# Attention steps that project V ahead of the column sums, with ScalarE and VectorE in that order and the gate spread out

## The edit

On TensorE the V projection of step n-2 is put in front of the column sums of the same step. ScalarE's order after the exponentials becomes: high parts of Q and K, first half of the probabilities of step n-1, copy of the sums of n-2, high part of the probabilities of n-1, high part of the values of n-2. VectorE adds the probabilities of n-1 before it scales the values of n-2. For steps 62 and 63 VectorE, and no longer GpSimd, subtracts the high part of the values. Of the gate, the two halves of a group go to two successive steps; the steps at which they are done change too, and the residual follows the product by two steps, at the latest in iteration 66. No arithmetic operation is added or left out.

```diff
--- before.py
+++ after.py
@@ -1289,6 +1289,7 @@
 QUADS = 4
 STEPS = 64
 MIXED_BY = 58
+LATE = 62
 RECENT = 4
 
 
@@ -1367,7 +1368,7 @@
     tanh_ok, gf_ok, prod_ok, pool_sum, dve_sum = (sem(n) for n in ("tanh_ok", "gf_ok", "prod_ok", "pool_sum", "dve_sum"))
     x2_dma, out_stored = t["x2_dma"], sem("out_stored")
     tiles = lambda z, g, h: z[:, 4 * g + 2 * h:4 * g + 2 * h + 2].rearrange("p t d -> p (t d)")
-    gate_step = (51, 55, 59, 61)
+    gate_step, product_step = (50, 53, 57, 61), (55, 59, 64, 67)
     block = ctx.enter_context(nc.Block())
 
     def real(n):
@@ -1423,7 +1424,7 @@
 
         pool.memset(ones[:].bitcast(F32), 1.0).then_inc(ones_ok, 1)
         for n in range(STEPS + 3):
-            if real(n - 3):
+            if real(n - 3) and n - 3 < LATE:
                 values_lo(real(n - 3))
             for m in range(gathers_by(n - 1), gathers_by(n)):
                 gather(m)
@@ -1433,10 +1434,9 @@
             if n == 54:
                 pool.wait_ge(x2_dma, 16 * 9)
             for g in range(3):
-                if n == 56 + 4 * g:
-                    residual(g, 0)
-                if n == 57 + 4 * g:
-                    residual(g, 1)
+                for h in range(2):
+                    if n == min(product_step[g] + 2 + h, STEPS + 2):
+                        residual(g, h)
 
     @block.tensor
     def _(pe):
@@ -1501,8 +1501,8 @@
                 queries(real(n))
                 keys(real(n))
             if real(n - 2):
+                values(real(n - 2))
                 column_sums(real(n - 2))
-                values(real(n - 2))
             if real(n - 3):
                 out_proj(real(n - 3))
             if real(n):
@@ -1571,14 +1571,14 @@
             if real(n):
                 queries_hi(real(n))
                 keys_hi(real(n))
+            if real(n - 1):
+                first_probs(real(n - 1))
             if real(n - 2):
                 copy_sums(real(n - 2))
             if real(n - 1):
-                first_probs(real(n - 1))
+                probs_hi(real(n - 1))
             if real(n - 2):
                 values_hi(real(n - 2))
-            if real(n - 1):
-                probs_hi(real(n - 1))
             for head in range(4, NH):
                 if split_step(head) == n:
                     weights_hi(head)
@@ -1636,10 +1636,14 @@
                                              first[:, 256 * b:256 * b + 256], ALU.mult, ALU.add)
             m.then_inc(probs_ok, 1)
 
-        def gate(g):
-            for h in range(2):
-                dve.wait_ge(tanh_ok, 2 * g + h + 1)
-                dve.scalar_tensor_tensor(tiles(f, g, h), th[:, h], 1.0, tiles(f, g, h), ALU.add, ALU.mult).then_inc(gf_ok, 1)
+        def last_values_lo(s):
+            dve.wait_ge(vshi_ok, s.n + 1)
+            dve.wait_ge(vslo_ok, s.n)
+            dve.tensor_tensor(vslo[:, s.n % 2], vs[:], vshi[:, s.n % 2].bitcast(F32), ALU.subtract).then_inc(vslo_ok, 1)
+
+        def gate(g, h):
+            dve.wait_ge(tanh_ok, 2 * g + h + 1)
+            dve.scalar_tensor_tensor(tiles(f, g, h), th[:, h], 1.0, tiles(f, g, h), ALU.add, ALU.mult).then_inc(gf_ok, 1)
 
         def product(g, h):
             dve.wait_ge(acc_ok, 12 + g + 1)
@@ -1647,7 +1651,7 @@
             dve.scalar_tensor_tensor(tiles(f, g, h), tiles(f, g, h), 0.5, tiles(s1, g, h), ALU.mult, ALU.mult).then_inc(prod_ok, 1)
 
         first_weights_lo(0)
-        for n in range(STEPS + 4):
+        for n in range(STEPS + 5):
             if real(n - 1):
                 row_max(real(n - 1))
             if real(n - 2):
@@ -1661,16 +1665,18 @@
             if real(n):
                 queries_lo(real(n))
                 keys_lo(real(n))
+            if real(n - 1):
+                add_probs(real(n - 1))
             if real(n - 2):
                 scale_values(real(n - 2))
-            if real(n - 1):
-                add_probs(real(n - 1))
+                if n - 2 >= LATE:
+                    last_values_lo(real(n - 2))
             for g in range(4):
-                if n == gate_step[g] + 1:
-                    gate(g)
-                if n == 55 + 4 * g:
-                    product(g, 0)
-                    product(g, 1)
+                for h in range(2):
+                    if n == gate_step[g] + 1 + h:
+                        gate(g, h)
+                    if n == product_step[g] + h:
+                        product(g, h)
         dve.wait_ge(x2_dma, 16 * 9)
         for h in range(2):
             dve.wait_ge(prod_ok, 6 + h + 1)
```

## The computation

```python
x = L0_attn_x                                   # (8, 256, 256)
...                                             # layer 0: causal attention * silu(Hadamard ffn)
xn = layernorm(x)
# L1 attention: 16 heads of 128
scores = einsum('bhqd,bhkd->bhqk', q, k) / sqrt(128)
probs = softmax(scores, axis=-1)
values = einsum('bhqk,bhkd->bhkd', probs, v)    # v times the column sums of probs
s = einsum('bsf,fh->bsh', values, w_o)
# L1 ffn: mixture of experts, 8 of 32, and a shared expert
g = silu(moe(xn))
x = x + s * g
```

## Baseline

| what | before |
|---|---|
| time, median of 3 runs | 1347.29 us (1346.51 to 1348.14) |
| the profiled execution, its time | 1344.51 us |
| its span | 1342.7 us |
| TensorE matmul busy | 1199.9 us (89%) |
| VectorE busy | 939.0 us (70%) |
| ScalarE busy | 773.4 us (58%) |
| GpSimd busy | 607.7 us (45%) |
| mean granted TensorE clock | 0.964 |
| first and last row maximum of the last attention | 830.9 us and 1321.1 us |

### Profiler output for the unedited kernel

The page is one execution under the profiler, slowest core; times in us unless marked ns, Lnnn a source line. Parts: engine busy times, 40 slices in busy tenths (PEclk is TensorE's granted clock), DMA queues, the critical chain, the costliest instruction groups (busy, mean ns, idle before and its releaser), DMA issues. The chain is left out here.

```text
span 1342.7 us, 27082 instructions
## 1 busy us (share of the span) xinstructions
PE 1199.9 (89%) x8306; PEld 1089.2 (81%) x8307; DVE 939.0 (70%) x2167; ACT 773.4 (58%) x2225; POOL 607.7 (45%) x485
## 2 busy tenths in 40 slices
PE   1599999999999469799999996999999999999995
PEld 0499999999999347699999985888887888888885
DVE  6366666666766488577777774777778767777776
ACT  2265655656656226444444443777777777777773
POOL 6111111111111224466666653677667767776622
PEclk9799999999999679799999998999999999999998
DMA  5220220220220670366566685433233332222200
GB/s 193 79 62 20 86 83 21 71 87 25 61 87 9 218 284 0 124 179 179 178 176 175 180 149 128 123 56 63 40 59 60 59 43 33 41 40 40 48 17 32
DMA packets 96854, 121.12 MB, mean 90 GB/s; under 512 B 14336, under 2 KB 84608, under 8 KB 96768
## 3 DMA queue, kind: packets, MB, share of 16 engines
q1 hardware_dynamic: 68592, 77.59, 17.5%
q0 software_dynamic: 26112, 40.39, 17.2%
q10 hardware_dynamic: 2064, 2.10, 0.4%
HBM read 84.12 MB, written 35.91 MB: 89 GB/s over the span
## 5 line engine op out<-in xcount | busy, mean ns | idle before, releaser
L1417 POOL DMA_INDIRECT x<-y_scratch,slots x128 | 205.5, 1606 | 30.9 <-issue 28.4
L1198 POOL DMA_INDIRECT xg<-xn_scratch,ids x160 | 153.0, 956 | 106.9 <-DVE hid_r L1263 93.2
L583 POOL TENSOR_TENSOR hlo<-hid,hhi 128x256 fp32r<-128x256 f32 x64 | 47.2, 738 | 338.3 <-ACT hhi L394 338.3
L1220 PE MATMUL psGr<-xT,wgu 128*128 128x128 f32 x1280 | 172.3, 278 | 3.5 <-issue 2.5
L1220 PEld LDWEIGHTS psGr<-xT,wgu 128*128 128x128 f32 x1280 | 157.0, 193 | 5.3 <-issue 3.2
L1412 POOL TENSOR_TENSOR vals_lo<-vals,vals_hi 128x512 fp32r<-128x512 f32 x64 | 99.8, 1559 | 100.6 <-ACT vals_hi L1551 100.6
L1525 ACT ACTIVATE e<-psS,negmax 128x256 f32<-128x256 f32 x256 | 117.8, 472 | 44.2 <-DVE negmax L1597 44.2
L377 ACT ACTIVATE e<-psS,negmax 128x128 f32<-128x128 f32 x128 | 47.1, 368 | 161.1 <-DVE negmax L488 157.3
L1597 DVE TENSOR_REDUCE negmax<-psS 128x2 f32<-128x512 f32 x128 | 87.7, 690 | 34.9 <-PE psS L694 33.3
L1240 ACT ACTIVATE xT<-psXr 128x256 f32<-128x256 f32 x160 | 61.5, 384 | 70.9 <-PE psXr L1211 70.3
L1229 PE MATMUL psDr<-expert_w,hid_r 128*128 x320 | 97.1, 385 | 0.5 <-DVE hid_r L1263 0.5
(11 more groups left out here) (274 smaller groups left out, 4280.3 us busy)
## 6 DMA issues: line engine op xcount, KB each, us to landing
y_scratch<-y SPq DMA_DIRECT2D x160, 128.0 KB
expert_w<-in_experts SPq DMA_DIRECT2D x4, 3072.0 KB, 24.3
scratch_or_raw<-in_heads SPq DMA_DIRECT2D x16, 512.0 KB, 3.6
q_stack<-qk_scratch SPq DMA_DIRECT2D x96, 64.0 KB, 2.4
k_stack<-qk_scratch SPq DMA_DIRECT2D x96, 64.0 KB, 2.3
qk_scratch<-qch SPq DMA_DIRECT2D x8, 512.0 KB, 2.9
qk_scratch<-kch SPq DMA_DIRECT2D x8, 512.0 KB, 3.2
xg<-xn_scratch,ids POOLq DMA_INDIRECT x160, 3.1
```

What stands on the lines that cost most here:

```text
L1198: pool.indirect_dma_start(xg[:, n % RING], None, routed["xn_dram"], bass.IndirectOffsetOnAxis(ap=ids[:, n:n + 1], axis=0)).then_inc(gather ...
L1220: m = pe.matmul(psG[b.k % 2][:, P * j:P * (j + 1)], wgu[:, b.k % 2, 256 * c + P * j:256 * c + P * (j + 1)], xT[:, b.k % 2, c * P:(c + 1) * ...
L1417: pool.indirect_dma_start(f[:, tile], None, routed["y_dram"], bass.IndirectOffsetOnAxis(ap=routed["slots"][:, tile, k:k + 1], axis=0), com ...
```

## Measured

The edit saved 1.7% of the run time.

| | before | after |
|---|---|---|
| time, median of 6 runs | 1346.91 us (1345.06 to 1348.14) | 1322.92 us (1321.75 to 1325.47) |
| ratio, 95% interval | | 0.9826 (0.9815 to 0.9836) |
| the profiled execution, its time | 1344.51 us | 1321.95 us |
| its span | 1342.7 us | 1320.1 us |
| first Q matmul of the attention to the end | 518.95 us | 496.44 us |

The kernel is faster by 1.74% (1.64% to 1.85%), 24.0 us between the medians. The two profiled spans differ by 22.6 us, and 22.5 of it lies behind the first Q matmul of the last attention (823.75 us before, 823.66 us after), so nearly all of it is made where the change acts.

A forecast was written before the change was run, and what follows sets the result against it. The prediction took TensorE to bound the kernel where the change acts. It summed 13.8 us (shorter waits) and 3.8 us (tail) to 17.6 us, so 1347.3 - 17.6 = 1329.7 us; it predicted 1330 us, range 1325 to 1339 us.

The forecast's parts named there:

- TensorE bounds this part: Where the change acts, TensorE works almost without a gap; its waits for probs_lo, before the column sums, total 19.0 us.
- The 21 shorter waits: TensorE's waits for probs_lo other than the two longest: 13.8 us, 0.66 us each, all expected to go.
- V in front covers any wait up to 1.38 us: On TensorE, the V projection takes 1.38 us; put before the column sums, it covers waits up to that length.
- V needs only an old input: On TensorE, the V projection was said to need only an old input; it takes 1.38 us.
- The scaled values come 0.7 us later: In each step, the sums' copy follows V, delaying scaled values about 0.7 us; the projection, one step later, has slack.
- The last output projection starts 3.8 us earlier: In the tail, the last output projection was to start 3.8 us earlier against the last scores.
- The first long wait: In the tail, TensorE's 3.19 us wait for probs_lo was to go but for a few tenths.
- The second: In the tail, TensorE's 2.06 us wait for probs_lo was to stay in part, behind VectorE's subtraction and half a product.
- The strongest rival: GpSimd's later work delays probs_lo and Q/K low parts: 0.37 us in each of 64 steps, 1352 us; slower: 0.04.

## Afterwards

### Why the direction was right and the size was not

The main cause of the gain: in 12 of the attention's steps GpSimd subtracts the high part of a later head's weights in one instruction of 2.40 us (head_lo). It held VectorE's probs_lo, the low part of the probabilities (2.73 us instead of 0.68), and with it TensorE's column sums. These 12 steps, and 3 disturbed right behind one, took 8.45 to 8.60 us instead of 7.44. V in front of the column sums covers this wait. By itself it would bring up another one: GpSimd's vals_lo, the low part of the scaled values, stands behind head_lo and is then too late for the output projection. The new order of ScalarE and VectorE lets head_lo start earlier (0.36 us into the step, where with V first alone it was 1.35), so that vals_lo is in time. The steps 3 to 49 gained 15.0 of the 22.5 us by which the attention became shorter; the steps 50 to 62, where the gate was spread, gained 2.8 us, and the tail 4.65 us.

Point by point:

- *TensorE bounds this part, and its waits for probs_lo are what can be gained.* Right. One of 23 such waits is left, and from 850 to 1230 us TensorE has no idle time (380.00 of 380.00 us busy, 368.08 before).
- *The 21 shorter waits add to 13.8 us, and that is what comes back.* This is the step that failed: the term was sized by the listed waits and should have been sized by the steps. The steps with these waits gained 18.3 us: 15.0 in the steps 3 to 49, 2.8 in the steps 50 to 62 and 0.46 in step 63 ahead of its scores (6.46 us before, 6.00 after, where the list has 0.22). In a step with a listed wait of 0.77 us the last K matmul starts at 1035.92 us and the column sums at 1037.08 us, 1.16 us apart where 0.23 is usual: 0.93 us are lost, since the modelled end of a matmul (0.39 us) lies 0.16 us behind the start of its usual successor. The next matmul comes 0.31 us later instead of 0.24. So the wait costs 1.00 us, and the step is 8.45 instead of 7.44 us long. 15 steps were over by 15.5 us together, where the list of waits has 11.9.
- *V in front covers any wait up to 1.38 us.* Right for the waits for probs_lo, and wrong as an account of the gain. With V first alone the kernel took 1338.91 us (0.9929 of before, 0.9908 to 0.9950), and its attention was shorter by 9.2 us, not by 13.8 or 18.3: the 15 waits for probs_lo in the steps 3 to 49 went, but 12 of 0.3 us for vals_lo came, in steps of 8.01 us, and in the steps 50 to 62 five waits in front of the scores took the place of the five for probs_lo.
- *V needs only an old input.* Not in the tail. There the last V projection waited 1.16 us for VectorE's scaled values of the step before, which are read from the tile that it writes.
- *The scaled values come 0.7 us later, but the projection behind them has the slack; the order of the other engines was given no term.* They come 0.56 us later (5.41 instead of 4.85 us into an undisturbed step). The slack holds with the whole change, but in the step shown it is 0.19 us, and the order given no term is what provides it. With the old order put back in the changed kernel, the time was 1333.72 us against 1322.92 us, and its attention was 7.7 us longer. With V first and that old order, but head_lo moved behind vals_lo on GpSimd and cut in pieces, the 12 steps came down to 7.44 us: in these steps the order works through this chain. By itself, without V first, the order brought the kernel to 1336.86 us (0.9921, 0.9899 to 0.9943), as much as V first by itself. That the whole change held both parts, and so brought the waits' full cost back, is luck for a forecast that had only one of them.
- *The last output projection starts 3.8 us earlier against the last scores.* It starts 4.2 us earlier (12.54 us behind the last scores instead of 16.72). The first long wait, 3.19 us, went wholly. The second did not shrink: 2.06 us before, and 1.16 us in front of V and 1.03 us in front of the column sums after. Between the last column sums and the last output projection 1.43 us were saved (3.50 instead of 4.93 us), as V no longer stands between them and VectorE does the subtraction. The gate's part alone took 3.4 us off the tail.
- *The strongest rival: GpSimd's work, moved later, stretches most steps, 1352 us.* Half of it came. probs_lo is still held in 12 steps (2.50 us), and in 17 others it now takes 1.40 to 1.85 us, as none did before. But V stands in front of the column sums, TensorE does not wait, and the 12 steps are longer than the others by 0.04 to 0.16 us only.

As spans go, 13.8 + 3.8 = 17.6 us were forecast and 22.5 us measured. 4.5 of the 4.9 us that were missed lie in the waits' real cost, 0.4 us in the tail. With 18.3 in place of 13.8 the sum would have been 1325.2 us, still just inside the range. The rest of the way to 1322.92 us is the 0.4 us of the tail and the 1.9 us between the spans' 22.5 us and the 24.4 us from 1347.3 to 1322.92 us. The medians of all runs lie 24.0 us apart, with an interval of 22 to 25 us, so this last part is not told apart from scatter.

The three parts do not add up: alone they shorten the attention by 9.2 us (V first), 10.7 us (the order) and 5.4 us (the gate), 25.3 us together, and the whole change by 22.5 us. V first and the order take away parts of the same waits.

### What to carry to other kernels

Size a wait that comes back in a loop by the length of the loop's step with and without it, not by the listed idle time: here a listed 0.77 us was 1.00 us, and 21 waits listed at 13.7 us were worth 18.3 us. When independent work is moved in front of a wait, ask which tile is next to come late in the same step; here it was vals_lo, a few tenths behind. And where some steps of a loop are longer than the others, look for the one long instruction that only those steps have, on any engine.

### What the runs showed of the hardware

One engine's instruction can hold another's until it ends. GpSimd's subtraction of two SBUF tiles (128x1024, 2.40 us) held VectorE's subtraction of two SBUF tiles (0.68 us by itself) for 2.73 us; in four pieces it held it for 1.06 us. The hold ends with the instruction: probs_lo was done 0.55 us after head_lo ended, and 0.54 us after the first of the four pieces did. The Trainium skill, "SBUF — State Buffer", section "Who interferes with whom", says that a VectorE instruction with two SBUF inputs contends with a GpSimd instruction that reads SBUF. Its section "SBUF: two separate sides" says that whichever of the two starts first has the shared ports for the whole instruction. In the 12 steps the trace agrees: head_lo starts 0.22 us ahead of probs_lo, and with four pieces the hold is shorter. In the 3 others the trace shows another order: the record of probs_lo starts about 0.4 us before that of vals_lo, and probs_lo still takes 2.83 to 2.86 us and ends 0.56 us after it. GpSimd's records overlap each other there (in the lines shown a gather ends 0.55 us after vals_lo starts), so their starts are rough, and the cause stays open.

A short wait of TensorE costs more than the idle time that the profile lists for it. With a listed wait of 0.77 us the start of the column sums was 0.93 us late, and the following matmul another 0.07 us, with the granted clock at 1.00 (2.4 GHz) all the while. The Trainium skill, "TensorE: Matmul & The Clock Gate", section "Step-by-step: what each phase is for", says that in a stream the drain of one matmul is hidden behind the fill of the next and that an isolated one can't hide it. No run here isolates the drain: 0.16 of the 0.93 us come from the modelled end of a matmul, which lies that far behind the usual start of its successor, and what makes the 0.07 us is not shown.
